# A clear of 256 words a partition behind each row gather of a four-layer graph network

**Trace summary.** One profiled execution on the slowest core, in us unless ns is written; L12 is line 12 of the kernel. 1 busy time (PEld: TensorE's weight loads), 2 busy tenths in 40 slices (PEclk: granted clock), 3 DMA queues, 4 the chain that ended last, 5 costly groups with the idle time before them and its releaser, 6 DMA issues.

```text
span 19936.7 us, 173433 instructions
## 1 busy us (share of the span) xinstructions
PE 11646.8 (58%) x54473; PEld 9432.4 (47%) x54473; DVE 10335.6 (52%) x11022; ACT 6712.4 (34%) x5442; POOL 13468.2 (68%) x13642
## 2 busy tenths in 40 slices
PE   5666666666999978999963333333333233333332
PEld 4555555554777766777743333333333233333332
DVE  6666666663333333333335555555555466666664
ACT  1111111113566644666533333333333122222221
POOL 6777777776666656666656555555555577777776
PEclk8888888888999999999986666666666555555555
DMA  1111111111111111111111111111111122222221
GB/s 31 25 25 25 25 25 25 25 24 38 48 47 47 47 38 42 47 47 47 47 38 29 31 31 30 33 31 31 31 31 31 32 47 47 45 47 46 46 47 33
DMA packets 820175, 725.19 MB, mean 36 GB/s; under 512 B 440043, under 2 KB 738619, under 8 KB 819369
## 3 DMA queue, kind: packets, MB, share of 16 engines
q1 hardware_dynamic: 384006, 583.04, 8.8%
q0 software_dynamic: 436000, 140.61, 7.4%
HBM read 556.23 MB, written 166.38 MB: 36 GB/s over the span
## 4 chain that ended last, share of the span: by engine, by line
POOL 35%; PE 30%; issue 12%; DVE 8%; DVEq 6%; ACTq 4%; DMA 3%; ACT 2%; SPq 1%; POOLq 0%
POOL deep L569 33%; PE PS L724 21%; PE PS L726 5%; PE PS L783 4%; DVEq L926 4%; DVE big L1132 3%; DMA wide<-edge_types 3%; POOL deep L578 2%; ACTq L884 2%; ACT deep L892 2%; ACTq L894 2%; DVE deep L1281 1%; DVEq L1104 1%; DVEq L1137 1%; DVE acc L1103 1%
## 5 line engine op out<-in xcount | busy, mean ns | idle before, releaser
L569 POOL DMA_INDIRECT deep<-table,idx x13125 | 12985.5, 989 | 6001.1 <-issue 3896.9
L724 PE MATMUL PS<-tparts,hot 125*128 125x400 f32 x20000 | 4325.5, 358 | 443.4 <-DVE deep L1281 268.9
L1132 DVE TENSOR_TENSOR big<-PS,deep 128x768 f32<-128x768 f32 (+4 forms) x2750 | 2985.9, 1086 | 2815.0 <-PE PS L783 2223.4
L724 PEld LDWEIGHTS PS<-tparts,hot 125*128 125x128 f32 x20000 | 3484.2, 188 | 948.9 <-issue 614.2
L783 PE MATMUL PS<-wx,hot 115*128 115x272 f32 x12500 | 1938.6, 318 | 3169.2 <-ACT hot L901 2948.4
L783 PEld LDWEIGHTS PS<-wx,hot 115*128 115x128 f32 x12500 | 1831.7, 215 | 3276.0 <-issue 2974.6
L783 PE MATMUL PS<-w,hot 90*128 90x256 f32 x6250 | 1517.3, 428 | 2654.9 <-DVE big L1132 2451.9
L892 ACT ACTIVATE deep<-wide,negrel 128x3200 bf16<-128x3200 bf16 x375 | 1096.8, 2956 | 5562.2 <-DMA wide<-edge_types 5561.9
L1281 DVE TENSOR_REDUCE deep<-PS 128x64 f32<-128x1600 f32 x750 | 1160.5, 1547 | 3431.9 <-PE PS L726 3431.9
L685 PE MATMUL PS<-w0b_sb,big 128*128 128x256 f32 x6250 | 1950.6, 464 | 1413.2 <-DVE big L1132 1375.0
L783 PEld LDWEIGHTS PS<-w,hot 90*128 90x128 f32 x6250 | 1370.5, 326 | 2801.7 <-DVE big L1132 2609.0
(11 more groups left out here) (268 smaller groups left out, 5857.8 us busy)
## 6 DMA issues: line engine op xcount, KB each, us to landing
deep<-table,idx POOLq DMA_INDIRECT x13125, 2.4
wide<-edge_types SPq DMA_DIRECT2D x250, 800.0 KB, 4.2
wide<-pick_codes SPq DMA_DIRECT2D x250, 640.0 KB, 3.8
running<-msg SPq DMA_DIRECT2D x250, 212.5 KB, 2.0
running<-msg SPq DMA_DIRECT2D x250, 200.0 KB, 1.9
running<-msg SPq DMA_DIRECT2D x125, 400.0 KB, 2.5
wide<-in_edge_attr SPq DMA_DIRECT2D x125, 200.0 KB, 2.5
idx<-in_src SPq DMA_DIRECT2D x625, 12.5 KB, 1.8
```

The costliest lines, as they stand in the source:

```text
L569: pool.indirect_dma_start(g[:, j, 0:GW[l]], None, tab_dram[l][:, :], bass.IndirectOffsetOnAxis(ap=idx[:, s, j:j + 1], axis=0)).then_inc(ga ...
L724: pe.matmul(o, poneh[0:NQ, m, c], tparts[0:NQ, k, m * JC:m * JC + JC], start=m == 0 and k == 0, stop=False)
L1132: dve.tensor_tensor(products(j), matv(l, j, n), xs, ALU.mult).then_inc(mats_free, 1)
```

**Timings so far.**

- time, median of 3 runs: 19939.45 us (19932.49 to 19939.92)
- profiled execution: own time, span: 19938.49 us, 19936.7 us
- busy share of the span: PE, PEld, DVE, ACT, POOL: 58%, 47%, 52%, 34%, 68%
- POOL's gathers, L569: 13125, busy 12985.5 us, idle before them 6001.1 us, of it 3896.9 us "issue"
- chain that ended last, by engine: POOL 35%, PE 30%, issue 12%, DVE 8%, DVEq 6%, ACTq 4%, DMA 3%

**Computes.**

```python
x = _layernorm(x + _L0_gnn_ref(x, edge_attr_16, ..., edge_index), axis=-1)   # NNConv: 16x16 matrix per edge from an MLP
x = _layernorm(x + _L1_gnn_ref(x, edge_index, edge_weight, ...), axis=-1)    # two GCN convolutions
x = _layernorm(x + _L2_gnn_ref(x, deg_isqrt[:, None], ..., src, dst, edge_type_230), axis=-1)  # matrix per relation, hyperbolic
x = _layernorm(x + _L3_gnn_ref(x, edge_attr_16, ..., src, dst, edge_type_90), axis=-1)         # matrix per relation, attention
# in every layer:
src = node_attr[edge_index[0]]                          # the gather
messages = ...
out = jax.ops.segment_sum(messages, edge_index[1], num_segments=n_nodes)
```

**Change tried.** A buffer of 256 words a partition is added, and behind every gather of a chunk GpSimd clears it and drains. Nothing reads the buffer. The 100 gathers after a pass are as before.

```diff
@@ -156,6 +156,7 @@
         image = deep[:, S * CH * 17:S * CH * 17 + 32 * NJ]
+        pause = sb("pause", [P, 256])
         wide = sb("wide", [P, 3 * CH * P // 2])
@@ -569,6 +570,8 @@
                             pool.indirect_dma_start(g[:, j, 0:GW[l]], None, tab_dram[l][:, :],
                                                     bass.IndirectOffsetOnAxis(ap=idx[:, s, j:j + 1], axis=0)
                                                     ).then_inc(gathered[s], 16)
+                            pool.memset(pause[:, :], 0.0)
+                            pool.drain()
```

**Effect.** Slower: a run takes 117.4% more time than it did.

The kernel with the change takes 43350.23 us (median; 43327.7 to 43375.3) against 19939.69 us before: 2.1741 times as long, 95% interval 2.1719 to 2.1762. The forecast was 23950 us, with a range from 22500 to 26300 us. The profiled execution has a span of 43367.9 us and a mean granted TensorE clock of 0.595 of full speed (0.759 before).

What follows compares the result with a forecast made beforehand. GpSimd's gather line was taken as the bound: 0.45 us more a period, less slack from load waits, gave 2812 us (first and last passes) + 975 (picking) + 219 (fourth), about 4006 us, so 23950 us, range 22500 to 26300.

Steps and rivals of the forecast that it cites:

- the price of the drain: Behind each gather's clear: a drain adds about 0.12 us, read from a drain after a small clear.
- 0.45 us more for each gather: Each of the 13,125 gather periods on GpSimd grows by 0.45 us, slightly over 0.31 + 0.12 for clear and drain.
- the gap was taken to stay: Between gathers on GpSimd: the 0.30 us gap remains unchanged, and clear and drain are added to the period.
- The clear was sized rightly: Behind each gather: a 256-word clear takes 0.31 us, estimated from clears of 128 words (0.20 us) and 8 words (0.11 us).
- the rival by which clear and drain fit into the 0.30 us and cost nothing: Between gathers on GpSimd: clear and drain fit, the period stays, about 19940 us; chance of the same time 0.04.
- held-back clears: On GpSimd: clears held back by VectorE would push the time above the forecast; no size given.
- TensorE's clock: On TensorE: a lower clock as it waits more would push the time above the forecast; no size given.
- The structure of the sum: 6250 gathers pay in full, 3750 picking-pass gathers less 0.19 us, 3125 fourth-pass gathers less 0.38 us of load waits.
- The direction: Whole kernel: slower with chance 0.93, the same 0.04, faster 0.03.
- GpSimd as the limit: First and last passes: gathers wait only for GpSimd itself; in the other passes they also wait for loads.

**Why the prediction was wrong.**

**The main cause.** The title names only the clear, but it is the drain that made the kernel 2.17 times as slow. A drain on GpSimd behind a gather (an indirect DMA) waits until the gather's rows have landed. In the changed kernel a drain ends 72 to 73 ns after the landing of the gather in front of it (13,125 pairs, 1st to 99th percentile). A gather lands 2.4 us after it starts, though its instruction takes only 0.95 us. Before the change a gather started every 1.25 us, so two transfers were on the way most of the time; with the drain there is never more than one. The period became, in us, 2.37 to the landing + 0.07 to the drain's end + 0.70 to the start of the next gather = 3.14. With the drain alone, no clear at all, the kernel took 43105.36 us; with a plain wait for each gather's landing in place of clear and drain it took 43717.28 us; with the clear and nothing that stops GpSimd 21204.48 us.

**The step that failed: the price of the drain.** The forecast of 23950 us made each gather's period 0.45 us longer, 0.31 us for the clear and 0.12 us for the drain, rounded up. The 0.12 us came from a drain in the kernel's setup behind a small clear. That drain had only the engine's own short operations to wait for. Behind a gather it has a transfer to wait for, and the number needed stood in the page before, in the row of the gathers' issues (the last column is the median from issue to landing, in us):

```profile
deep<-table,idx POOLq DMA_INDIRECT x13125, 2.4
```

The term "0.45 us more for each gather" is really 3.14 - 1.25 = 1.89 us. About 1.49 us of it lie between the end of the gather and the end of the drain (2.44 - 0.95), where the forecast had 0.45 us for clear and drain together.

**The second part of that step: the gap was taken to stay.** The prediction kept the 0.30 us between gathers and added to it. Once GpSimd's sequencer (the part that issues its instructions) has been stopped, the next gather starts only 0.69 to 0.78 us after what it waited for has ended; with the drain this adds about 0.39 us to each period. With the drain replaced by a wait for the end of the clear alone, the gap was 0.78 us, the period 2.06 us and the time 29472.48 us: against the clear without a stop (21204.48 us) that is 8268 us, more than the whole rise of about 4010 us that was forecast.

**The clear was sized rightly and then did not matter.** It took 325 ns (0.31 us forecast). Run without any stop it lengthened the period by 0.19 us, since the gap shrank from 0.30 to 0.17 us, and the time by 6.4% (1.0618 to 1.0653 times); the rival by which clear and drain fit into the 0.30 us and cost nothing holds for 0.13 us of the clear only. Under the drain it lies inside the wait for the landing: taking it away from the changed kernel gave back 245 us, 0.6%. They are not spread over the gathers: the median period is 3.14 us with the clear and 3.13 us without it, and some 200 us lie in 173 of the gaps between a drain and the next gather, at a few fixed places of the loop. Why those gaps are longer stays open. Of what the prediction named as pushing upwards, neither held-back clears nor TensorE's clock was the cause: each clear took 311 to 359 ns, and TensorE holds 0% of the kernel's last-ending chain of waits, where it held 30% before.

**The structure of the sum held.** It counted 6,250 gathers of the first and last pass in full. From the longer period it took 0.19 us off for each of the 3,750 gathers in the picking passes and 0.38 us for each of the 3,125 in the fourth, the time that these gathers had waited for loads anyway. With the measured 1.89 us it gives 11,813 + 6,375 + 4,719 = 22,907 us, so 42,846 us, 1.2% under the 43350.23 us measured. With the 0.19 us of the clear alone it gives 21,127 us, where 21204.48 us were measured. Pass by pass the rise from first to last gather is within 6% of this sum too, for instance 4884 us in the fourth pass against 4719. The direction was right, and so was GpSimd as the limit; one term was too small by a factor of four.

**How the 2.4 us to the landing divide.** The trace has each gather's 32 DMA packets. In the changed kernel the instruction takes 0.95 us, the first packet starts 0.70 us after it, the packets take 0.41 us, and the landing is recorded 0.32 us after the last packet's end (medians of 13,125 gathers; the median landing is 2.36 to 2.38 us in every pass). Of a GpSimd DMA, the Trainium skill, page "DMA: Bandwidth & Descriptors", section "Anatomy of one DMA — SWDGE (gpsimd) path", says that about 2.0 us are fixed, and that most of this is the wait for the receipt of the write and not the making of descriptors. The size is near the 2.37 us measured here, but the division is not borne out: as the packets are recorded, 1.65 us pass before the first one starts and only 0.32 us after the last one ends.

The Trainium skill, page "Perfetto Trace Analysis", section "Sequencer-only Instruction (DRAIN, etc)", says that the profiler reports such an instruction from the start of its execution to its end. That is how the drain's 2.63 us (median) are read here, and its end at the landing fits.

**What to carry to other kernels.**

A drain on GpSimd behind its own gathers was priced here by the transfer still in flight and not by the last compute operation. Other engines and other kinds of DMA were not tried. Before a drain is priced, look at the time from issue to landing of the engine's DMAs, and compare it with the period at which they start. Where the period is the shorter one, transfers overlap, and a wait for the landing put between them, drain or semaphore, turns a rate into a latency (1.25 us into 3.14 us here). If it is enough that the engine's own compute operation has ended, a wait on that operation's semaphore is cheaper (29472 us here in place of 43350 us), and other buffers with a wait that lags by a few operations are cheaper still (21204 us).

**What the runs showed of the hardware that was not expected.**

- A drain of GpSimd covers its indirect DMAs up to their landing; it ended 72 to 73 ns after it. With the drain alone one gather was held up and landed after 5.3 us, and the longest drain of that stretch took 5.5 us. The drain goes with the landing as the semaphore records it, not with the last DMA packet: from that packet's end to the drain's end it is 0.33 to 0.56 us (1st to 99th percentile).
- After a stop of the sequencer the next gather starts 0.69 to 0.78 us later, where back-to-back gathers show a gap of 0.30 us. I read the difference as issue that is otherwise hidden behind the gather before; no run shows this apart.
- A clear slips partly into the gap between gathers: 0.33 us of work lengthened the period by 0.19 us where nothing stopped GpSimd.
- TensorE's granted clock was lower in a pass where it now had less to do: in the second picking pass it was 95% busy at 1.00 of full speed (2.4 GHz) before, and 59% busy at a mean of 0.63 after, between its two levels of 1.2 and 2.4 GHz; the mean of that pass's largest group of matmuls went from 358 to 456 ns. That cost nothing here, since TensorE holds 0% of the chain.
